# Local attention on one Trainium2 core: the output projection once for a half, the softmax division one step earlier, and the value transfers ahead of the exchanges in SyncE's order

## The chip, the cores and the metric

The kernel runs on one core of one Trainium2 chip. The metric is device time in microseconds, from the first to the last instruction of a launch with what lies around it; smaller is better. The engines of a core are TensorE (PE; its weight loads are PEld), VectorE (DVE), ScalarE (ACT), GpSimd (POOL) and SyncE (SP), which here issues the transfers. Each works through its own instructions in order and waits on semaphores for the others.

## The reference, cut to what matters

Two layers of attention and feed-forward work on x of shape (8, 512, 128). The change touches the first feed-forward block only: six layers (DEPTH) of local attention followed by a small gated feed-forward, each with its own weights.

```python
def attn_layer(x, Wqkv, qs, ksc, Wo):          # x: shifted tokens, 8 x 512 x 128
    q, k, v = split(x @ Wqkv)                  # 16 heads of 64
    q = l2norm(q) * qs
    k = l2norm(k) * ksc
    q = q * cos * scale + rotate_half(q) * sin * scale
    k = k * cos * inv + rotate_half(k) * sin * inv
    sim = einsum(bq, bk2) * 8                  # windows of 32 queries, keys of this window and the one before
    attn = softmax(where(mask, -max, sim))
    out = einsum(attn, bv2)
    return out @ Wo                            # 1024 -> 128
for i in range(6):
    x = attn_layer(shift_tokens(x), ...) + x
    x = ffn_layer(shift_tokens(x), ...) + x
```

## The kernel before, in words

Everything is float32, with channels or keys on the partitions. The stream x of one stage lies in SBUF as m.xn, 128 channels by 4096 tokens, the same for all layers. A layer is two stages (local_attention, feed_forward), each closed by a barrier of all engines, inside a loop over the six layers.

In local_attention the work is cut into 16 halves: a half is one of the 8 batches with 8 of the 16 heads (4 pairs of heads, "pl"). A half has four items, t = 0 to 3, each 128 tokens of its 512. All engines walk through the same list of steps, one item a step; "step 2" below is a step with t = 2. While the items of half h are attended, the next half g = h + 1 is prepared, spread over the same four steps. One counter i names the item of a step, so item(i - 1) is the one before.

What a step holds on each engine, in the order of the code:

- TensorE: scores of item i (L905 adds the mask, L914 the products); turn of the first four probability matrices of item i - 1 (L929); project of item i - 2 (L956: the attended rows of that item through Wo, four products of 128 columns); in steps 0 and 1 a projection for half g (L850); turn of the second four (L929); sums of squares for the norms of g (L869) in steps 1 and 2; value products of item i - 1 in two parts (L946), with projections between; in step 3 the norms and their spreading (L878, L886, L898); last the value projection of g (L860), and in step 3 two projections of the half after.
- VectorE: the reciprocal of the row sums of item i - 1 (L671); the maximum of item i's scores (L659) and nm, that maximum times a norm (L664); the copy of the first turned four to SBUF (pt, L677); add, the projected rows of item i - 2 into m.xn (L683); rotary units of g, each two products of 512 columns (L614, L618), three units in steps 0 and 1, two in step 2; between the first unit and the others the copy of the second turned four; in step 3 the reciprocal norms (L628 to L648) and the scaling of the keys (L654).
- ScalarE: the copy of the attended rows of item i - 2 (L821); squares (L788); the copy of the values of g projected a step before, from PSUM to vst (L801); the exponentials of item i with their row sums (L811); in step 2 the roots of the norms (L794).
- GpSimd: the division of item i - 1's probabilities by their sums, in two parts (L724); the second sum of the rotary units (L734), which needs the exchanged product t; once in two halves the shifted input of the next batch (L716, L718).
- SyncE: for each rotary unit two transfers that exchange neighbouring partitions (t to t, L756); for each two items of values three transfers that lay them out by windows (vst to vb, L766 to L769).

Two places bind the engines together. The values' projection and the turned probabilities share a PSUM bank (pt_ps), so the first turn of a step waits until ScalarE has copied the values out. And ScalarE's copy of item 0's values waits until the transfers of the half before have landed. The bank of the attended rows (pv_ps) is also the projection's output (o_ps). Three banks (a_ps) go round in a ring for everything else of the preparation.

In feed_forward the weights w1 and w2 are loaded at the start, the next layer's attention weights behind them; at its end VectorE makes the rotary tables of the next layer from the fixed ones (rot0 to rot) with the layer's scales.

Of the kernel before, what the change touches and what calls it, by code (L numbers as in the profile page):

```python
# [8 lines left out]
ALU = mybir.AluOpType  # L9
# [545 lines left out]
def rotary_tables(dve, m):  # L555

    for i in range(4):
        last = dve.tensor_scalar(m.rot[:, i, :], m.rot0[:, i, :], m.qks[:, i // 2:i // 2 + 1],
                                 QK_SCALE if i < 2 else 1.0, ALU.mult, ALU.mult)
    return last  # L560


def local_attention(nc, m):
# [10 lines left out]
    with stage(nc, "loc", "xs", "a", "sq", "t2", "t1", "swap0", "swap1", "swap2", "sum", "ss", "sd", "nt", "rn", "mn",  # L574
# [3 lines left out]
        v_ps, o_ps = pt_ps, pv_ps[:, 0:P]  # L578
        scored = s_ps[:, :, 0:PH * KB]

        def ring(g, use):

            return a_ps[((NU + 2 + PH) * g + use) % 3]
# [24 lines left out]
        def _(dve):  # L608
# [11 lines left out]
            def reciprocal_norms(g):  # L620
# [5 lines left out]
                if g >= 2:  # L626
                    dve.wait_ge(s["exp"], KT * (g - 1))
                dve.reciprocal(m.rnl[:, g % 2, :, :, :],  # L628
                               ring(g, NU).rearrange("p (t c x) -> p t c x", t=KT, c=4)[:, :, :, 0:4])\
# [14 lines left out]
            def turned_parts(g):  # L644
# [3 lines left out]
                dve.tensor_copy(m.rnT, ring(g, NU + 1).bitcast(BF16)[0:6 * PH, 0:T]).then_inc(s["rtev"], 1)  # L648

            def scale(g, pl):  # L650
# [3 lines left out]
                dve.tensor_tensor(key, ring(g, NU + 2 + pl), key, ALU.mult).then_inc(s["unit"], 1)  # L654
# [24 lines left out]
            def add(i):  # L679
                h, t = divmod(i, KT)  # L680
                here = slice(h // 2 * T + t * P, h // 2 * T + (t + 1) * P)
                dve.wait_ge(s["wo"], i + 1)
                dve.tensor_tensor(m.xn[:, here], o_ps, m.xn[:, here], ALU.add).then_inc(s["out"], 1)  # L683

            for i, h, t, g in steps():
                units = UNITS[t] if g is not None else ()
                if item(i - 1):
                    row_sums(i - 1)
# [4 lines left out]
                if item(i - 2):  # L693
                    add(i - 2)
# [6 lines left out]
                for n in units[1:]:  # L701
                    rotary(g, n)
                if t == KT - 1 and g is not None:
                    turned_parts(g)
                    for pl in range(PH):
# [3 lines left out]
        def _(pool):  # L709
            def shifted(r):  # L710
# [3 lines left out]
                if r:  # L714
                    pool.wait_ge(s["sum"], NU * (2 * r - 1) + 7)
# [20 lines left out]
            adds = ((0,), (1, 2, 3), (4, 5, 6), (7,))  # L736
            shifted(0)
            for i, h, t, g in steps():
                if item(i - 1):
                    normed(i - 1, 0)  # L740
                    normed(i - 1, 1)
                if g is not None:
                    for n in adds[t]:
                        rotated(g, n)
                if t == 2 and h % 2 == 0 and h // 2 + 1 < B:
                    shifted(h // 2 + 1)

        @block.sync
        def _(sp):
# [32 lines left out]
        def _(act):  # L782
# [34 lines left out]
            def attended(i):  # L817
                act.wait_ge(s["pv"], 2 * i + 2)
                if i >= 2:
                    act.wait_ge(s["wo"], i - 1)  # L820
                act.activation(m.at[:, i % 2, :, :], pv_ps.rearrange("p (l q) -> p l q", l=PH), ACT.Copy)\  # L821
# [18 lines left out]
        def _(pe):  # L840
# [33 lines left out]
            def turn_norms(g):  # L874
                pe.wait_ge(s["sd"], g + 1)
                pe.wait_ge(s["t1"], NU * g + 6)
                for t in range(KT):
                    mm = pe.transpose(ring(g, NU)[:, t * P:(t + 1) * P], m.nrm[:, t * P:(t + 1) * P], m.ident)  # L878
                mm.then_inc(s["nt"], 1)

            def turn_parts(g):
                out = ring(g, NU + 1).bitcast(BF16)[0:6 * PH, 0:T]
                pe.wait_ge(s["part"], 3 * (g + 1))
                pe.wait_ge(s["t1"], NU * g + 7)
# [5 lines left out]
            def spread(g, pl):  # L890
                pe.wait_ge(s["rtev"], g + 1)
                if pl == 0:
                    pe.wait_ge(s["t1"], NU * g + 8)
# [4 lines left out]
                pe.matmul(ring(g, NU + 2 + pl), m.spread[:, pl, :], m.rnT, start=True, stop=True).then_inc(s["bc"], 1)  # L898
# [33 lines left out]
            def values(i, c):  # L932
                h, t = divmod(i, KT)
                pe.wait_ge(s["ptd"], 2 * i + c + 1)
                if c == 0:
                    if i:
                        pe.wait_ge(s["out"], i)
# [14 lines left out]
            def project(i):  # L952
                h, t = divmod(i, KT)
# [1188 lines left out]
```

## Time and profile before

| | |
|---|---|
| time, median of 3 runs | 6849.25 us (6843.86 to 6854.31) |
| time of the profiled execution | 6849.11 us |
| its span, first to last instruction | 6847.3 us |
| busy: PE, PEld, DVE, ACT, POOL | 81%, 46%, 54%, 52%, 31% of the span |
| mean granted clock of TensorE | 0.893 of full speed |

The profile is one execution. Busy time of matmuls is modelled and overlaps a little: the spacing of their starts is the better measure. A wait is the idle time of an engine in front of an instruction, put down to what released it. The granted clock has two levels, 1.2 and 2.4 GHz; the number shown for a stretch is their mean as a share of 2.4.

### The profile page before, as it was taken

Reading aid. Unit: us, or ns where it says so; the run is one execution under the profiler, and the core shown is the slowest. Engines: PE = TensorE matmul, PEld = TensorE weight load, DVE = VectorE, ACT = ScalarE, POOL = GpSimd, SP = SyncE. Lnnn points to the kernel's source line nnn. Section 1 sums busy time; section 2 is a strip of 40 time slices with the busy share of each in tenths; the row PEclk is TensorE's granted clock in tenths of the full one; section 3 lists DMA queues with packets and bytes.
Section 4 is the critical chain, followed back from the end, with each engine's and each line's share of the span. In section 5 each row is a group of like instructions: output and inputs, shape, how many; then the busy total and the mean of one; then the engine's idle time right before and its main releaser. Section 6 shows DMA issues by size and latency. Waiting matters only on the chain. (4 is left out here: it accounts for less than half of the span.)

```text
span 6847.3 us, 130201 instructions
## 1 busy us (share of the span) xinstructions
PE 5534.8 (81%) x47568; PEld 3126.3 (46%) x47568; DVE 3693.9 (54%) x7128; ACT 3584.0 (52%) x10253; POOL 2138.5 (31%) x2065
## 2 busy tenths in 40 slices
PE   7988888888888888888888888888888418989983
PEld 3224555355544555445553555445554204545562
DVE  4225665566655665556655666556655674434442
ACT  3775665465555665456654666556654105545530
POOL 0113443143322443144431434234430014344213
PEclk8998998899989998889998999899988659999996
DMA  0003222122222222132221222122220000000026
GB/s 18 1 16 95 89 86 77 51 90 86 86 63 63 89 89 79 39 93 91 90 69 55 86 88 87 60 74 86 89 83 28 1 30 1 1 3 1 1 87 74
DMA packets 263754, 409.78 MB, mean 60 GB/s; under 512 B 43506, under 2 KB 86025, under 8 KB 261920
## 3 DMA queue, kind: packets, MB, share of 16 engines
q1 hardware_dynamic: 258288, 393.53, 18.8%
q0 software_dynamic: 4784, 7.45, 1.3%
q8 instruction: 392, 6.42, 0.4%
q14 instruction: 290, 2.38, 0.1%
HBM read 46.82 MB, written 11.53 MB: 9 GB/s over the span
## 5 line engine op out<-in xcount | busy, mean ns | idle before, releaser
L811 ACT ACTIVATE pr<-banks,nm,rnl 128x96 f32<-128x96 f32 x3072 | 1276.9, 437 | 360.0 <-DVE nm L664 358.8
L850 PE MATMUL banks<-xs,wqkv 128*128 128x512 f32 x1536 | 913.2, 693 | 76.2 <-POOL xs L718 65.6
L659 DVE TENSOR_REDUCE mx<-banks 128x8 f32<-128x768 f32 x384 | 367.8, 958 | 983.8 <-PE banks L914 983.8
L929 PE MATMUL banks<-ident,pr 128*96 128x128 f32 x3072 | 511.7, 293 | 477.3 <-ACT vst L801 212.6
L734 POOL TENSOR_TENSOR xq<-xcsd,t 128x512 f32<-128x512 f32 x384 | 488.6, 1272 | 1157.3 <-DMA t<-t 1156.9
L724 POOL TENSOR_TENSOR pr<-pr,ri 128x384 f32<-128x384 f32 x768 | 619.0, 827 | 655.0 <-DVE ri L671 648.7
L788 ACT ACTIVATE sqs<-banks 128x512 f32<-128x512 f32 x768 | 453.7, 601 | 487.2 <-PE banks L850 486.5
L677 DVE COPY pt<-banks 96x512 f32<-96x512 f32 x768 | 523.0, 681 | 318.4 <-PE banks L929 318.3
L734 POOL TENSOR_TENSOR kz<-xcsd,t 128x512 f32<-128x512 f32 x384 | 488.0, 1271 | 631.3 <-DMA t<-t 577.0
L929 PEld LDWEIGHTS banks<-ident,pr 128*96 128x96 f32 x3072 | 346.5, 134 | 671.3 <-issue 432.1
L811 ACT ACTIVATION_READ_ACCUMULATOR pr<-banks,nm,rnl 128x1 f32 x3072 | 646.7, 211 | 0.0
L946 PEld LDWEIGHTS banks<-pt,vb 96*64 96x64 f32 x12288 | 423.5, 140 | 371.5 <-issue 195.8
L614 DVE TENSOR_TENSOR t<-banks,rot 128x512 f32<-128x512 f32 x768 | 521.7, 679 | 86.3 <-ACT sqs L788 85.3
L946 PE MATMUL banks<-pt,vb 96*64 96x64 f32 x12288 | 517.4, 231 | 25.7 <-DVE pt L677 25.4
L618 DVE TENSOR_TENSOR xcsd<-banks,rot 128x512 f32<-128x512 f32 x768 | 520.4, 678 | 0.0
L821 ACT ACTIVATE at<-banks 128x512 f32<-128x512 f32 x384 | 229.2, 597 | 506.1 <-PE banks L946 499.8
L1179 POOL TENSOR_TENSOR pr<-pr,ri 128x256 f32<-128x256 f32 (+3 forms) x256 | 320.6, 1255 | 505.7 <-DVE ri L1215 505.7
L956 PE MATMUL banks<-at,wo 128*128 128x128 f32 x3072 | 459.7, 299 | 4.2 <-ACT at L821 4.2
L860 PE MATMUL banks<-wqkv,xs 128*128 128x512 f32 x768 | 461.9, 686 | 0.0
L956 PEld LDWEIGHTS banks<-at,wo 128*128 128x128 f32 x3072 | 423.2, 213 | 5.5 <-ACT at L821 5.0
L850 PEld LDWEIGHTS banks<-xs,wqkv 128*128 128x128 f32 x1536 | 287.4, 217 | 288.0 <-issue 130.8
L1265 ACT ACTIVATE pr<-banks,nm 128x512 f32<-128x512 f32 (+3 forms) x512 | 265.3, 523 | 264.1 <-DVE nm L1208 263.7
(287 smaller groups left out, 8816.8 us busy)
## 6 DMA issues: line engine op xcount, KB each, us to landing
t<-t SPq DMA_DIRECT2D x1536, 128.0 KB, 2.2
vb<-vst SPq DMA_DIRECT2D x192, 384.0 KB, 4.2
vb<-vst SPq DMA_DIRECT2D x192, 256.0 KB, 3.5
vb<-vst SPq DMA_DIRECT2D x96, 128.0 KB, 4.1
wqkv<-p_Wqkv SPq DMA_DIRECT2D x7, 1536.0 KB, 6.9
wup<-p_wup SPq DMA_DIRECT2D x16, 512.0 KB, 4.2
vb<-vst SPq DMA_DIRECT2D x96, 64.0 KB, 3.8
wdn<-p_wdn SPq DMA_DIRECT2D x16, 256.0 KB, 4.4
```

Of the source, the lines that this page charges most:

```text
L614: dve.tensor_tensor(m.t2[:, u % 3, :], ring(g, n), m.rot[:, 2 * z + 1, :], ALU.mult)\
L618: dve.tensor_tensor(m.t1[:, u % 4, :], ring(g, n), m.rot[:, 2 * z, :], ALU.mult).then_inc(s["t1"], 1)
L677: dve.tensor_copy(m.pt[0:KB, c, :], pt_ps[0:KB, :]).then_inc(s["ptd"], 1)
L724: pool.tensor_tensor(probs, probs, m.ri[:, i % 2, 4 * c:4 * c + 4].unsqueeze(2).to_broadcast([P, 4, KB]), ALU.mult).then_inc(s["norm"], 1)
L734: pool.tensor_tensor(out, m.t1[:, u % 4, :], m.t3[:, u % 3, :], ALU.add).then_inc(s["sum"], 1)
L788: act.activation(m.sqs[:, u % 6, :], ring(g, n), ACT.Square).then_inc(s["sq"], 1)
L811: last = act.activation(m.pr[:, i % 2, pl, a, :], s_ps[:, a, pl * KB:(pl + 1) * KB], ACT.Exp, bias=m.nm[:, i % 2, 2 * pl + a:2 * pl + a + ...
L850: pe.matmul(ring(g, n), m.wqkv[:, col:col + P], m.xs[:, g // 2 % 2, :], start=True, stop=True)\
L860: pe.matmul(v_ps, m.xs[:, g // 2 % 2, t * P:(t + 1) * P], m.wqkv[:, at:at + PH * P], start=True, stop=True)\
L929: mm = pe.transpose(pt_ps[0:KB, k * P:(k + 1) * P], m.pr[:, i % 2, 2 * c + k // 2, k % 2, :], m.ident)
L946: mm = pe.matmul(pv_ps[a * HDL:(a + 1) * HDL, pl * P + u * QB:pl * P + (u + 1) * QB], m.vb[0:KB, h % 2, 2 * t + u, hd * HDL:(hd + 1) * HDL ...
L956: mm = pe.matmul(o_ps, m.wo[:, place(h, pl), :], m.at[:, i % 2, pl, :], start=(pl == 0), stop=(pl == PH - 1), skip_group_check=True)
```

## The change

Five things are done to the stage of local attention.

1. project works on a whole half: four products of 512 columns instead of four of 128 for each item. It stands in step 2 of the next half, between the two turns. ScalarE collects the attended rows of four items in m.at; add is one instruction of 512 columns a half, behind the first pt copy of step 2. The projection's output goes into the ring of three banks, which gets one more use for each half (NU + 3 + PH).
2. The reciprocal of the row sums and the division belong to the item of the same step: VectorE does the reciprocal behind its second rotary unit (in step 2 behind the first, in step 3 ahead of the scaling), GpSimd the division between its rotary sums.
3. SyncE issues the three value transfers of a step ahead of all exchanges of that step.
4. GpSimd makes the shifted input in step 0 instead of step 2.
5. Memory for the longer m.at: the weights w1 and w2 of the feed-forward lie where the probabilities (m.pr) were, and the fixed rotary tables are loaded again for each layer into m.rot, which is then scaled in place.

```diff
-            for i in range(-KT, NI + 2):
+            for i in range(-KT, NI + KT - 1):
...
-            def add(i):
-                h, t = divmod(i, KT)
-                here = slice(h // 2 * T + t * P, h // 2 * T + (t + 1) * P)
-                dve.wait_ge(s["wo"], i + 1)
-                dve.tensor_tensor(m.xn[:, here], o_ps, m.xn[:, here], ALU.add).then_inc(s["out"], 1)
+            def add(h):
+                here = slice(h // 2 * T, (h // 2 + 1) * T)
+                dve.wait_ge(s["wo"], h + 1)
+                dve.tensor_tensor(m.xn[:, here], ring(h + 2, NU), m.xn[:, here], ALU.add).then_inc(s["out"], 1)
...
                 units = UNITS[t] if g is not None else ()
-                if item(i - 1):
-                    row_sums(i - 1)
+                early = 2 if t < 2 else 1
                 if item(i):
                     negmax(i)
                 if item(i - 1):
                     probs_t(i - 1, 0)
-                if item(i - 2):
-                    add(i - 2)
+                if t == 2 and h >= 1:
+                    add(h - 1)
...
-                for n in units[1:]:
+                for n in units[1:early]:
                     rotary(g, n)
                 if t == KT - 1 and g is not None:
                     turned_parts(g)
+                if item(i):
+                    row_sums(i)
+                for n in units[early:]:
+                    rotary(g, n)
...
-            adds = ((0,), (1, 2, 3), (4, 5, 6), (7,))
+            before_probs, behind_probs = ((), (1, 2), (4, 5), (7,)), ((0,), (3,), (6,), ())
...
                 units = UNITS[t] if g is not None else ()
-                for n in units[0:1]:
-                    swapped(g, n)
                 if before(i) and before(i)[1] % 2:
                     values_moved(before(i)[0], before(i)[1] - 1)
-                for n in units[1:]:
+                for n in units:
                     swapped(g, n)
...
-            def project(i):
-                h, t = divmod(i, KT)
-                pe.wait_ge(s["atev"], i + 1)
+            def project(h):
+                g = h + 2
+                pe.wait_ge(s["atev"], KT * (h + 1))
+                if g < NH:
+                    pe.wait_ge(s["t1"], NU * g + 6)
                 for pl in range(PH):
-                    mm = pe.matmul(o_ps, m.wo[:, place(h, pl), :], m.at[:, i % 2, pl, :], start=(pl == 0),
-                                   stop=(pl == PH - 1), skip_group_check=True)
+                    mm = pe.matmul(ring(g, NU), m.wo[:, place(h, pl), :], m.at[:, h % 2, pl, :], start=(pl == 0),
+                                   stop=(pl == PH - 1))
...
-                if item(i - 2):
-                    project(i - 2)
+                if t == 2 and h >= 1:
+                    project(h - 1)
...
-        nexts = attention_loads(m, d, layer + 1)
+        nexts = [(m.rot, d["c_rot"])] + attention_loads(m, d, layer + 1)
```

How the order of instructions moves, at three places. Line numbers behind the change are those of its own file.

GpSimd, one half in the middle of a layer, from the last rotary sum of a half's step 3 on (xq and kz are rotated queries and keys, summed from the two products xcsd and t; pr<-pr,ri is the division). Before:

```order
L734 TENSOR_TENSOR kz<-xcsd,t_1 128x512
L724 TENSOR_TENSOR pr<-pr,ri 128x384 x2
L734 TENSOR_TENSOR xq<-xcsd,t_1 128x512
L724 TENSOR_TENSOR pr<-pr,ri 128x384 x2
L734 TENSOR_TENSOR kz<-xcsd,t_1 128x512
L734 TENSOR_TENSOR xq<-xcsd,t_1 128x512
L734 TENSOR_TENSOR kz<-xcsd,t_1 128x512
L724 TENSOR_TENSOR pr<-pr,ri 128x384 x2
L734 TENSOR_TENSOR xq<-xcsd,t_1 128x512
L734 TENSOR_TENSOR kz<-xcsd,t_1 128x512
L734 TENSOR_TENSOR xq<-xcsd,t_1 128x512
L724 TENSOR_TENSOR pr<-pr,ri 128x384 x2
```

Behind the change:

```order
L740 TENSOR_TENSOR kz<-xcsd,t_1 128x512
L730 TENSOR_TENSOR pr<-pr,ri 128x384 x4
L740 TENSOR_TENSOR xq<-xcsd,t_1 128x512
L740 TENSOR_TENSOR kz<-xcsd,t_1 128x512
L740 TENSOR_TENSOR xq<-xcsd,t_1 128x512
L730 TENSOR_TENSOR pr<-pr,ri 128x384 x2
L740 TENSOR_TENSOR kz<-xcsd,t_1 128x512
L740 TENSOR_TENSOR xq<-xcsd,t_1 128x512
L740 TENSOR_TENSOR kz<-xcsd,t_1 128x512
L730 TENSOR_TENSOR pr<-pr,ri 128x384 x2
L740 TENSOR_TENSOR xq<-xcsd,t_1 128x512
```

The divisions of steps 0, 1 and 2 each have one sum fewer ahead of them: the sums of units 0, 3 and 6 now follow the division (the x4 is the division of step 3 and that of step 0).

VectorE, one step 2 in the middle of a layer (t_1 and xcsd are the two products of a rotary unit, ri the reciprocal of the row sums, xn the add). Before:

```order
L671 RECIPROCAL ri<-rsum 128x8
L659 TENSOR_REDUCE mx<-banks 128x8
L664 TENSOR_TENSOR nm<-mx,rnl 128x8
L677 COPY pt<-banks 96x512
L683 TENSOR_TENSOR xn<-banks,xn 128x128
L614 TENSOR_TENSOR t_1<-banks,rot 128x512
L618 TENSOR_TENSOR xcsd<-banks,rot 128x512
L677 COPY pt<-banks 96x512
L614 TENSOR_TENSOR t_1<-banks,rot 128x512
L618 TENSOR_TENSOR xcsd<-banks,rot 128x512
```

Behind the change:

```order
L660 TENSOR_REDUCE mx<-banks 128x8
L665 TENSOR_TENSOR nm<-mx,rnl 128x8
L678 COPY pt<-banks 96x512
L683 TENSOR_TENSOR xn<-banks,xn 128x512
L615 TENSOR_TENSOR t_1<-banks,rot 128x512
L619 TENSOR_TENSOR xcsd<-banks,rot 128x512
L678 COPY pt<-banks 96x512
L672 RECIPROCAL ri<-rsum 128x8
L615 TENSOR_TENSOR t_1<-banks,rot 128x512
L619 TENSOR_TENSOR xcsd<-banks,rot 128x512
```

The add is four times as wide, and the rotary units and the second pt copy stand behind it; the reciprocal has moved from the next step's head to the place ahead of the last unit.

TensorE, the same step 2 from its scores on (pr turned by ident is L929, at with wo the projection, sqs the sums of squares, pt with vb the value products, the last the value projection). Before:

```order
L914 MATMUL banks<-kz,xq 64x96 x16
L929 MATMUL banks<-ident,pr 96x128 x4
L956 MATMUL banks<-at,wo 128x128 x4
L929 MATMUL banks<-ident,pr 96x128 x4
L869 MATMUL banks<-sqs,heads 32x512 x4
L946 MATMUL banks<-pt,vb 64x64 x16
L860 MATMUL banks<-wqkv,xs 128x512
```

Behind the change:

```order
L920 MATMUL banks<-kz,xq 64x96 x16
L935 MATMUL banks<-ident,pr 96x128 x4
L964 MATMUL banks<-at,wo 128x512 x4
L935 MATMUL banks<-ident,pr 96x128 x4
L875 MATMUL banks<-sqs,heads 32x512 x4
L952 MATMUL banks<-pt,vb 64x64 x16
L866 MATMUL banks<-wqkv,xs 128x512
```

The projection of step 2 is four times as wide; from steps 0, 1 and 3 it is gone.

## Rows read from the trace of the kernel before

**Rows 1.** Window over fifteen halves of layer 1: us, busy by engine, clock, DMA.

```profile
core 0: us, PE busy (x) PEld busy (x) DVE busy (x) ACT busy (x) POOL busy (x), PEclk, DMA share, GB/s
1343.30:1970.70 627.40, 526.19 (x5642) 316.09 (x5641) 387.26 (x761) 383.25 (x1244) 253.85 (x253) 0.93 0.29 88
```

**Rows 2.** TensorE's waits over the run: us in total, times, longest.

```profile
PE banks L929 <- ACT vst L801: 212.6, 109, 3.5
PE banks L929 <- POOL pr L724: 169.8, 78, 3.8
```

**Rows 3.** Windows: steps 0 to 3 of one half, then another half's step 3.

```profile
1506.31:1514.58 8.27, 8.15 (x92) 5.01 (x90) 6.31 (x12) 6.63 (x22) 1.57 (x2) 1.00 0.29 79
1514.58:1525.28 10.70, 9.14 (x99) 5.16 (x98) 6.49 (x12) 6.04 (x21) 5.66 (x6) 1.00 0.43 151
1525.28:1533.10 7.82, 6.36 (x93) 4.10 (x92) 5.97 (x10) 4.87 (x18) 3.72 (x5) 1.00 0.16 54
1533.10:1548.45 15.35, 12.40 (x102) 7.78 (x100) 7.01 (x17) 7.99 (x23) 6.73 (x8) 0.78 0.23 64
2206.62:2217.87 11.25, 9.10 (x101) 5.71 (x100) 7.08 (x17) 7.98 (x23) 5.00 (x6) 1.00 0.33 87
```

**Rows 4.** TensorE in order of time, same half: start, us, what [idle before].

```profile
1506.31 0.49 PE L905 MATMUL banks<-mlocal,ident 128*128 128x384 bf16 x2
...
1508.19 1.06 PE L956 MATMUL banks<-at,wo 128*128 128x128 f32 x8
1509.08 1.02 PE L850 MATMUL banks<-xs,wqkv 128*128 128x512 f32 x2
1509.94 0.60 PE L929 MATMUL banks<-ident,pr 128*96 128x128 f32 x4
...
1512.14 0.69 PE L946 MATMUL banks<-pt,vb 96*64 96x64 f32 x16
1512.76 1.12 PE L850 MATMUL banks<-xs,wqkv 128*128 128x512 f32 x2
...
1517.45 0.61 PE L929 MATMUL banks<-ident,pr 128*96 128x128 f32 x4 [1.56 <-ACT vst L801]
...
1536.52 0.69 PE L929 MATMUL banks<-ident,pr 128*96 128x128 f32 x4 [2.10 <-POOL pr L724]
```

**Rows 5.** ScalarE and SyncE's queue in order of time, steps 0 and 1.

```profile
1511.43 0.67 SPq L766 DMA_DIRECT2D vb<-vst  x1
...
1512.07 0.23 ACT L811 ACTIVATION_READ_ACCUMULATOR pr<-banks,nm,rnl 128x1 f32 x1
...
1516.71 0.60 ACT L801 ACTIVATE vst<-banks 128x512 f32<-128x512 f32 x1 [2.19 <-DMA vb<-vst]
```

**Rows 6.** GpSimd in order of time, steps 2 and 3.

```profile
1527.47 1.27 POOL L734 TENSOR_TENSOR kz<-xcsd,t 128x512 f32<-128x512 f32 x1
1532.85 1.27 POOL L734 TENSOR_TENSOR xq<-xcsd,t 128x512 f32<-128x512 f32 x1 [4.10 <-DMA t<-t]
...
1535.63 1.61 POOL L724 TENSOR_TENSOR pr<-pr,ri 128x384 f32<-128x384 f32 x2
```

**Rows 7.** VectorE in order of time, steps 0 and 2.

```profile
1508.68 0.17 DVE L664 TENSOR_TENSOR nm<-mx,rnl 128x8 f32<-128x8 f32 x1
1508.77 0.68 DVE L677 COPY pt<-banks 96x512 f32<-96x512 f32 x1
1509.37 0.28 DVE L683 TENSOR_TENSOR xn<-banks,xn 128x128 f32<-128x128 f32 x1
...
1511.96 0.68 DVE L618 TENSOR_TENSOR xcsd<-banks,rot 128x512 f32<-128x512 f32 x1
...
1527.65 1.12 DVE L664 TENSOR_TENSOR nm<-mx,rnl 128x8 f32<-128x8 f32 x1
...
1529.49 0.67 DVE L614 TENSOR_TENSOR t<-banks,rot 128x512 f32<-128x512 f32 x1
```

**Rows 8.** Window over the feed-forward stage of layer 0, columns as in rows 1.

```profile
1212.00:1325.00 113.00, 97.43 (x250) 44.87 (x251) 55.22 (x98) 45.14 (x59) 1.46 (x3) 0.86 0.09 28
```

**Rows 9.** DMA issues of the page: engine, count, KB each, us to landing.

```profile
wqkv<-p_Wqkv SPq DMA_DIRECT2D x7, 1536.0 KB, 6.9
```

More of the change, by code:

```diff
@@ L557, in rotary_tables @@
     for i in range(4):
-        last = dve.tensor_scalar(m.rot[:, i, :], m.rot0[:, i, :], m.qks[:, i // 2:i // 2 + 1],
+        last = dve.tensor_scalar(m.rot[:, i, :], m.rot[:, i, :], m.qks[:, i // 2:i // 2 + 1],
                                  QK_SCALE if i < 2 else 1.0, ALU.mult, ALU.mult)
@@ L653, in scale @@
                 dve.wait_ge(s["sum"], NU * g + 2 * pl + 2)
-                dve.tensor_tensor(key, ring(g, NU + 2 + pl), key, ALU.mult).then_inc(s["unit"], 1)
+                dve.tensor_tensor(key, ring(g, NU + 3 + pl), key, ALU.mult).then_inc(s["unit"], 1)
             def negmax(i):
@@ L704, in _ @@
                     turned_parts(g)
+                if item(i):
+                    row_sums(i)
+                for n in units[early:]:
+                    rotary(g, n)
+                if t == KT - 1 and g is not None:
                     for pl in range(PH):
@@ L713, in shifted @@
                     pool.wait_ge(s["v"], 2 * KT * (r - 1))
-                if r:
-                    pool.wait_ge(s["sum"], NU * (2 * r - 1) + 7)
+                if r >= 2:
+                    pool.wait_ge(s["norm"], 2 * KT * (2 * r - 2))
+                elif r:
+                    pool.wait_ge(s["sum"], NU)
                 pool.tensor_copy(m.xs[0:half, r % 2, :], m.xn[0:half, r * T:(r + 1) * T]).then_inc(s["xs"], 1)
@@ L734, in rotated @@
                 pool.tensor_tensor(out, m.t1[:, u % 4, :], m.t3[:, u % 3, :], ALU.add).then_inc(s["sum"], 1)
-            adds = ((0,), (1, 2, 3), (4, 5, 6), (7,))
+            before_probs, behind_probs = ((), (1, 2), (4, 5), (7,)), ((0,), (3,), (6,), ())
             shifted(0)
             for i, h, t, g in steps():
[L739 to L745, printed above, removed]
-                    shifted(h // 2 + 1)
+                if t == 0 and h % 2 == 0 and 0 <= h and h // 2 + 1 < B:
+                    shifted(h // 2 + 1)
+                for n in before_probs[t] if g is not None else ():
+                    rotated(g, n)
+                if item(i):
+                    normed(i, 0)
+                    normed(i, 1)
+                for n in behind_probs[t] if g is not None else ():
+                    rotated(g, n)
         @block.sync
@@ L891, in spread @@
                 pe.wait_ge(s["rtev"], g + 1)
-                if pl == 0:
-                    pe.wait_ge(s["t1"], NU * g + 8)
+                if pl == 0 and g >= 2:
+                    pe.wait_ge(s["out"], g - 1)
                 if pl == 1:
@@ L897, in spread @@
                     pe.wait_ge(s["unit"], PH * g + 1)
-                pe.matmul(ring(g, NU + 2 + pl), m.spread[:, pl, :], m.rnT, start=True, stop=True).then_inc(s["bc"], 1)
+                pe.matmul(ring(g, NU + 3 + pl), m.spread[:, pl, :], m.rnT, start=True, stop=True).then_inc(s["bc"], 1)
             def scores(i):
@@ L936, in values @@
                     if i:
-                        pe.wait_ge(s["out"], i)
+                        pe.wait_ge(s["atev"], i)
                     if t == 0:
@@ L1940, in build @@
                     m.t1 = m.xcsd
+                    w12 = m.pr.rearrange("p b l a k -> p (b l a k)")
+                    m.w1 = w12[:, 0:2 * DIN]
+                    m.w2 = w12[:, 2 * DIN:2 * DIN + 3 * D].rearrange("p (k d) -> p k d", k=3)
                     m.hid, m.ge, m.xsh = m.t2, m.t3[:, 0:2, :], m.vst[:, 0:2, :]
@@ L2035, in start_local @@
     with stage(nc, "start", "loaded", "made") as (block, s):
[L2036 removed]
+        loads = [(m.rot, d["c_rot"])] + attention_loads(m, d, 0)
         @block.sync
```

29 lines of the change are left out of this document (13 added, 16 removed).

## The prediction

> **What bounds the kernel now.** I began with a window over one layer's local attention, to see how much of the program the changed code is. The loop runs once a layer, six times; in layer 1 its first fifteen halves take 627.4 us, 41.83 us each, at a mean granted clock of 0.93 [rows 1]. Six loops of sixteen halves are over half of the span. Then I read the waits of TensorE, summed over the run. TensorE runs its stream in order, and no other engine is as full (526 of these 627 us, the next 387), so a wait of TensorE moves the end of a half one for one. Two entries at line 929, the turning of the probabilities, stand out [rows 2]: 212.6 us for the copy of the values (vst, ScalarE) and 169.8 us for the division on GpSimd (pr). Together 382 us, 4.0 us for each of 96 halves.
>
> Last I took one half apart, by windows of its four steps [rows 3] and in order of time [rows 4]. Step 0 is 8.27 us with TensorE busy 8.15. Step 1 is 10.70 with 1.56 of waiting for vst; ScalarE's copy itself sits 2.19 us until the transfers of the half before have landed, and SyncE issued the first of these at 1511.43, 5.1 us into step 0 [rows 5], behind an exchange that waits for VectorE. Step 2 is 7.82, busy 6.36. Step 3 is 15.35: TensorE waits 2.10 us for the division, which GpSimd starts at 1535.63, because a rotary sum ahead of it waited 4.10 us for an exchange [rows 6]. After that the granted clock goes down: 0.78 over the step, so part of it ran at 1.2 instead of 2.4 GHz, and TensorE's busy time is 12.40 us. The same step of another half, at clock 1.00, has 9.10 [rows 3]. The fallen clock costs 3.3 us there. In step 1 a wait of 1.56 was followed by no fall [rows 3, 4].
>
> **What each part does, step by step.** Times below are from the start of a step's scores; the row at 1506.31 is that zero for step 0 [rows 4].
>
> *Value transfers first in SyncE's order.* ScalarE's copy of step 0 is done before the exponentials, 1.3 us in; from then on the transfers can go. That is 3.7 us earlier than now, so they land before the copy of step 1 asks for them, whose wait is 2.19 us [rows 5]. Nothing delays that copy then but the value projection, and TensorE's 1.56 in step 1 goes. The exchanges now stand behind three issues of some 0.7 us [rows 5]; the first exchange needs VectorE's product, which is not there before 3.7 us, so they lose nothing.
>
> *Division in the step of the exponentials.* Today the division of step 2 stands behind three sums; afterwards behind two, and the third, which waits for the late exchange, follows it. The reciprocal can go when the exponentials are done, 1512.30 or 6.0 us into the step [rows 5], and the division (two of 0.8 us [rows 6]) is then over at about 7.95, before the next step has made its scores. The 2.10 goes. In steps 0 and 1 VectorE comes to the reciprocal when its second rotary unit ends (1511.96 + 0.68, 6.33 us in; 6.13 without the add [rows 7]), so it stalls nothing there.
>
> *Rows out once for a half.* Four projections of 8 passes of 128 columns become one of 8 passes of 512. The small one takes 0.89 us (1508.19 to 1509.08), a 512-column projection in two passes 0.86 (1509.08 to 1509.94) [rows 4]. So 0.89 goes from each step and 4 x 0.86 = 3.43 comes into step 2: 3.56 against 3.43, a gain of 0.13 us a half. By the rows a pass costs what its columns cost, 0.11 and 0.43 us. The Trainium skill, "TensorE: Matmul & The Clock Gate", section "Back-to-back issue gap", gives a sustained 81 ns at 128 columns and 131 ns at 512; by that the wide form would cost 0.40 of the small ones, an estimate of 1.4 us instead of 3.43, and the rows here disagree with it.
>
> What goes was also a filler. In steps 0 and 1 TensorE did the projection while VectorE took the maximum, made nm and copied the first turned pair, which ends at 3.14 us (1508.77 + 0.68 [rows 7]). Without it TensorE comes to the second turn at 2.75 and waits until 3.28. The small add (0.28 us, about 0.2 of it not overlapped [rows 7]) is gone too, so the second rotary unit ends at 6.13; the projection behind it starts at 6.2, and the next scores 1.82 later (1512.76 to 1514.58 [rows 3, 4]): **step 0 becomes 8.0**, from 8.27; 0.89 taken out, 0.25 gained. **Step 1**: 10.70 - 1.56 - 0.89 + 0.54 = **8.8**.
>
> **Step 2** gets worse. TensorE: scores and first turn until 1.88 us (1508.19 [rows 4]), then 3.43 of projection, 5.3. VectorE has the add of a whole half (0.68, as its other 512-wide ones) behind the first copy and ahead of the rotary unit and the second copy. It waits until 5.6, when the last results are there, adds until 6.24, does the two products until 7.44, the copy until 8.12, and TensorE's second value product waits for that copy: 8.12 + 0.1, then 0.62 (1512.14 to 1512.76 [rows 4]) and 0.96 for the value projection, **9.8** against 7.82.
>
> **Step 3**: work 9.10 - 0.89 = 8.2. Waits: 0.95 for the first copy, which nothing but the 0.4 of turning the norms fills now, and some 1.05 in four pieces for reciprocals, second copy and the scaling of the keys; 2.0 together, near the 11.25 - 9.10 that the step at full clock has [rows 3]. **10.2**, against 15.35 or 11.25.
>
> Sum without anything else: 8.0 + 8.8 + 9.8 + 10.2 = 36.8 against 41.83. Two things come on top.
>
> *A held nm.* The little multiply comes 2.4 us into a step. At 1527.65 it took 1.12 us, ending as GpSimd's sum of 1527.47 (1.27 us) ended; with no sum beside it, at 1508.68, it took 0.17 [rows 6, 7]. Where are sums now at that time? From the end of a rotary product to its sum it is 2.69 us (1529.49 + 0.67 to 1532.85 [rows 6, 7]). In step 3 the last sum so runs from about 1.7 to 3.0: nm is held 0.6 us in each half. In step 0 the division ends at 7.95, and sums of 1.25 follow without a gap, at 9.2 and 10.45; nm of step 1 comes at 8.0 + 2.4, just where two of them meet. So it is nothing or 1.25; I take half.
>
> *The clock.* With pauses up to 1.5 us left in step 3, between the 1.56 without a fall and the 2.10 with one, I take a fall in step 3 of every other half (half of 3.3, 1.65) and in one of seven steps 1 (0.5). 36.8 + 0.6 + 0.6 + 1.65 + 0.5 = 40.15 a half, 1.68 less than 41.83; 90 halves, -151 us. The last half of a layer has no other work beside the wide projection (+1.1), and the loop's end waits for 3.43 + 0.68 instead of 0.89 + 0.28 (+2.9): 4 us in each of six layers, +24.
>
> The rotary tables' reload, 1 MB more in the feed-forward's queue, lies beside a stage of some 113 us in which the DMA engines are 0.09 busy [rows 8]; the weights that moved into the probabilities' place load when they loaded before. Both at nothing; uncovered the tables would be some 5 us a layer (1.5 MB land in 6.9 [rows 9]). 6849 - 151 + 24 = **6720 us**, from the profiled execution's 6849.1; the median of the runs is 6849.25.
>
> **The rivals.**
> *Little is held and the clock stays up* (chance 0.20): 36.8 + 0.8 = 37.6, 4.2 less for 90 halves, 6490. For it: the removed wait of 2.10 was the last thing ahead of a fall. Against: step 3 still pauses five times.
>
> *The filler is missed and the clock falls as often as now* (0.17, slower). One mechanism, the order of nm and sum: if in step 1 the sum begins just ahead of nm, its 1.25 opens a pause of 1.8 us in TensorE; with the pauses of step 3 the clock falls in nine of ten steps 3 (3.0) and in a third of the steps 1 (1.15). 36.8 + 0.6 + 1.25 + 3.0 + 1.15 = 42.8, 1.0 more for 90 halves and +24: 6960. It decides from 41.6 on, that is, where holding and clock cost over 4.8 us a half. The Trainium skill, "SBUF — State Buffer", section "Who interferes with whom", has the reason for the holding: a VectorE instruction with two SBUF inputs and a GpSimd one that reads SBUF exclude each other, and the first to start keeps the other out. By that rule, the trace agrees (1.12 for 0.17 us).
>
> *The waits only change their names* (0.07): what steps 1 and 3 win goes into step 2 (+2.0) and the clock; 6849.
>
> *A wide pass costs what a small one costs* (0.03): 8 x 0.11 instead of 3.43, 2.5 us for 90 halves off my case, 6490. The rows 0.11 and 0.43 speak against it. The Trainium skill's figures, cited above, go half of that way.
>
> **How the numbers follow.** My case has 0.53, and its own range is 6630 to 6810. The range for all reaches down to the better rival (6480) and up to 6900, over no change and halfway to the slow case; this leaves out about 0.18. A difference within 0.2% (14 us) can't be told from none. Faster: 0.51 of mine + 0.20 + 0.03 = 0.74; same 0.08; slower 0.18.
>
> **What would show it.** In the profile after: no wait of TensorE for vst at the first turn, and ScalarE's wait for vb gone; next to none for the division; the value transfers issued 1.4 us into step 0; steps of 8.0, 9 to 10, 9.8 and 10 to 13 us; in step 2 VectorE's wide add waiting over 2 us for the projection, and a new wait for pt at the second value product; the wide projection in passes of 0.43 us. I am wrong if the wide add finds its projection done, if the clock falls in step 3 as often as now, or if nm is held in most steps 1.

## The result and the profile after

The changed kernel takes 6582.0 us, the median of 4 runs (6577.87 to 6597.22), against 6846.56 for 4 runs of the kernel before on the same chip: ratio 0.9621, interval 0.9602 to 0.964. It is faster by 265 us; 129 were forecast. 6582 lies inside the range for all cases (6480 to 6900), below the one of the likeliest case (6630 to 6810).

The profiled execution took 6577.87 us. Fifteen halves of layer 1, from the first scores on, as in [rows 1]:

```profile
1296.97:1868.94 571.97, 504.65 (x5290) 266.75 (x5289) 382.80 (x717) 384.55 (x1244) 252.43 (x252) 0.97 0.31 96
```

A half takes 38.13 us (571.97 / 15) instead of 41.83, the clock is 0.97 instead of 0.93, and TensorE has 21.5 us less of busy time although it multiplies as much: a part of the gain is the clock. The four steps of one half, then two steps 3 of other halves, columns as in [rows 3]:

```profile
1334.80:1342.80 8.00, 7.50 (x84) 4.03 (x82) 6.11 (x11) 6.45 (x22) 1.61 (x2) 1.00 0.51 140
1342.80:1352.11 9.31, 8.39 (x91) 4.19 (x90) 6.49 (x11) 6.14 (x21) 6.38 (x6) 1.00 0.31 116
1352.11:1361.58 9.47, 8.95 (x94) 4.74 (x92) 6.03 (x10) 6.58 (x20) 4.17 (x5) 1.00 0.44 125
1361.58:1372.20 10.62, 8.35 (x94) 4.79 (x92) 7.17 (x16) 6.46 (x20) 5.48 (x7) 1.00 0.07 26
...
1473.61:1485.89 12.28, 10.00 (x93) 5.43 (x92) 7.17 (x16) 6.46 (x20) 4.27 (x5) 0.86 0.06 23
1513.37:1526.59 13.22, 11.40 (x93) 5.91 (x92) 7.14 (x16) 6.49 (x20) 5.53 (x7) 0.74 0.06 21
```

Step 3 still comes in two kinds, 10.6 us at full clock and 12 to 13 where the clock falls. TensorE's waits over the run (us in total, times, longest), to be held against [rows 2]:

```profile
PE banks L935 <- DVE pt L678: 295.0, 294, 2.0
...
PE banks L952 <- DVE pt L678: 74.6, 195, 0.5
```

The two waits of [rows 2], 382 us together, are gone from the list's head (of that for the division 10.5 us are left). What TensorE waits for at the turn now is VectorE's first pt copy, where the small projection used to lie. TensorE around two second turns (steps 0 and 3) and in step 2, in order of time (start, us, what, idle before):

```profile
1338.08 0.61 PE L935 MATMUL banks<-ident,pr 128*96 128x128 f32 x4 [0.38 <-DVE pt L678]
...
1353.83 3.60 PE L964 MATMUL banks<-at,wo 128*128 128x512 f32 x8
1357.27 0.60 PE L935 MATMUL banks<-ident,pr 128*96 128x128 f32 x4
...
1360.00 0.69 PE L952 MATMUL banks<-pt,vb 96*64 96x64 f32 x16 [0.53 <-DVE pt L678]
...
1365.40 0.61 PE L935 MATMUL banks<-ident,pr 128*96 128x128 f32 x4 [1.51 <-DVE pt L678]
```

The wide projection takes 3.44 us (1353.83 to 1357.27), the forecast 3.43. The same half in SyncE's queue and on ScalarE, GpSimd and VectorE:

```profile
1336.11 0.67 SPq L773 DMA_DIRECT2D vb<-vst  x1
```

```profile
1343.00 0.60 ACT L806 ACTIVATE vst<-banks 128x512 f32<-128x512 f32 x1 [0.26 <-PE banks L866]
```

```profile
1341.11 1.61 POOL L730 TENSOR_TENSOR pr<-pr,ri 128x384 f32<-128x384 f32 x2 [10.60 <-DVE ri L672]
...
1344.43 1.26 POOL L740 TENSOR_TENSOR kz<-xcsd,t 128x512 f32<-128x512 f32 x1
```

```profile
1345.17 0.55 DVE L665 TENSOR_TENSOR nm<-mx,rnl 128x8 f32<-128x8 f32 x1
...
1357.47 0.69 DVE L683 TENSOR_TENSOR xn<-banks,xn 128x512 f32<-128x512 f32 x1 [1.66 <-PE banks L964]
```

The value transfers go 1.3 us into step 0, and ScalarE's copy of step 1 waits for TensorE's product alone, no longer for a transfer [rows 5]. The division is over at 1342.72, before the next step begins. nm, which stands beside a sum here, ends as that sum ends (1345.72 and 1345.69). The add waits 1.66 us for the projection.

For all six layers I took each step's length from the starts of the scores, and as fallen those steps in which the granted clock was at its lower level. The means, over the 90 halves that prepare a next one:

| step | before | after | without a fall, after | fallen, before and after |
|---|---|---|---|---|
| 0 | 8.20 | 7.93 | 7.96 | |
| 1 | 11.91 | 9.56 | 9.56 | 34 and 0 of 90 |
| 2 | 7.22 | 9.34 | 9.36 | |
| 3 | 14.55 | 11.47 | 10.48 | 82 and 37 of 90 |

By the records of the granted clock, 40 of the 82 falls of step 3 before begin 3.2 to 5.2 us into the step, at the end of the wait for the division or soon behind it, and 42 from 7.7 us on, in the stretch of the norms and behind it. The 37 after begin 5.4 to 8.6 us in. These counts, and those below, are of one profiled execution of each kernel.

The last half of a layer prepares none: its steps 0 to 2 take 22.39 us together for 19.16, the wide projection in step 2 being 2.85 of it. From the first to the last scores of a layer, the last half with them, the six loops lose 302.6 us. Between the last scores of layer 0 and the first of layer 1 there are 154.44 us for 148.87; this and its like give 31.4 us back, which leaves the 271.2 between the profiled executions.

### The profile page after: what moved, and what is told of

The parts are those of the page before. It is cut to its first block and busy times, and to the rows that moved or that the text cites. A ratio compares the mean times of both kernels' runs of the same rounds, so it can differ in the third digit from the quotient of the medians.

```text
span 6576.1 us, 125347 instructions
## 1 busy us (share of the span) xinstructions
PE 5439.9 (83%) x45264; PEld 2819.6 (43%) x45264; DVE 3681.7 (56%) x6840; ACT 3589.0 (55%) x10253; POOL 2129.2 (32%) x2065
## 5 line engine op out<-in xcount | busy, mean ns | idle before, releaser
L856 PE MATMUL banks<-xs,wqkv 128*128 128x512 f32 x1536 | 863.0, 659 | 75.7 <-POOL xs L724 66.2
L935 PE MATMUL banks<-ident,pr 128*96 128x128 f32 x3072 | 488.7, 283 | 319.1 <-DVE pt L678 295.0
L952 PE MATMUL banks<-pt,vb 96*64 96x64 f32 x12288 | 540.5, 233 | 74.6 <-DVE pt L678 74.6
L935 PEld LDWEIGHTS banks<-ident,pr 128*96 128x96 f32 x3072 | 312.8, 128 | 585.3 <-issue 539.0
L856 PEld LDWEIGHTS banks<-xs,wqkv 128*128 128x128 f32 x1536 | 273.2, 206 | 280.4 <-issue 120.6
L964 PE MATMUL banks<-at,wo 128*128 128x512 f32 x768 | 362.2, 616 | 4.2 <-ACT at L827 4.2
L1216 DVE TENSOR_REDUCE nm<-banks 128x2 f32<-128x256 f32 (+3 forms) x256 | 210.9, 824 | 260.7 <-PE banks L1358 260.7
L920 PE MATMUL banks<-kz,xq 64*64 64x96 f32 x12288 | 351.1, 253 | 0.0
```

What stands on the lines that cost most here:

```text
L856: pe.matmul(ring(g, n), m.wqkv[:, col:col + P], m.xs[:, g // 2 % 2, :], start=True, stop=True)\
L935: mm = pe.transpose(pt_ps[0:KB, k * P:(k + 1) * P], m.pr[:, i % 2, 2 * c + k // 2, k % 2, :], m.ident)
L952: mm = pe.matmul(pv_ps[a * HDL:(a + 1) * HDL, pl * P + u * QB:pl * P + (u + 1) * QB], m.vb[0:KB, h % 2, 2 * t + u, hd * HDL:(hd + 1) * HDL ...
```

## The experiments

All times are medians; the kernel before took 6842 to 6853 beside them.

**Value transfers first, alone** (from the kernel before):

```diff
-                for n in units[0:1]:
-                    swapped(g, n)
                 if before(i) and before(i)[1] % 2:
                     values_moved(before(i)[0], before(i)[1] - 1)
-                for n in units[1:]:
+                for n in units:
                     swapped(g, n)
```

> The kernel before with one part of the change: SyncE issues the value transfers ahead of the exchanges. Theory (each removed wait of TensorE is worth itself and the fall of the clock behind it): ScalarE's wait for vb and TensorE's for vst in step 1 go (some 195 of 212.6 us), and the clock no longer falls in step 1; step 1 goes from 11.9 us to about 9.3, step 3 stays at 14.5: 90 x 2.6 = 235 us less, 6610 us. Rival (the gain of the whole change comes from the wide projection): only the wait itself goes or is filled by the next one, 6700 to 6850 us.

6575.73, ratio 0.9611 (0.9579 to 0.9644): one move in SyncE's order gives as much as the whole change. Step 1 goes from 11.91 to 9.59 and its clock never falls (0 of 90 for 34). Step 3 gets 0.66 us shorter, with falls in 65 of 90 for 82, but keeps its wait, 210.3 us in all:

```profile
PE banks L927 <- POOL pr L724: 210.3, 116, 4.1
```

**Division alone** (from the kernel before: the reciprocal behind the second rotary unit, the division of the same step's item ahead of one sum less):

```diff
-            adds = ((0,), (1, 2, 3), (4, 5, 6), (7,))
+            before_probs, behind_probs = ((), (1, 2), (4, 5), (7,)), ((0,), (3,), (6,), ())
...
+                if item(i):
+                    row_sums(i)
```

> The kernel before with one part of the change: reciprocal and division in the step of the exponentials, with GpSimd's new order of sums and shifted inputs. Theory: the 169.8 us wait for the division in step 3 goes, a wait of about 1 us for vst takes its place there, and the clock falls in fewer steps 3: 14.5 us to about 12, 90 x 2.5 = 225 us less, 6620 us; step 1 stays at 11.5 to 12. Rival (wide projection): 6750 to 6850 us.

6762.33, 0.9896 (0.9859 to 0.9934): a miss, and it lies in the clock. The wait for the division goes, and at its place TensorE waits some 1 us for the values, as expected: 212.6 in [rows 2] becomes 279.2, of which 195 are step 1's, as before, and 84 stand in step 3, 0.93 us a half. A later wait, for VectorE's parts of the norms, grows to 97.3 us in step 3, from 72.9. One step 3:

```profile
PE banks L936 <- ACT vst L808: 279.2, 180, 3.6
...
1505.82 0.61 PE L936 MATMUL banks<-ident,pr 128*96 128x128 f32 x4 [0.94 <-ACT vst L808]
...
1510.36 0.39 PE L893 MATMUL banks<-ident,parts 128*24 128x128 bf16 x4 [1.55 <-DVE parts L641]
```

Step 3 only goes from 14.55 to 13.87, and its clock falls in 76 of 90. All 76 falls begin 7.2 us or more into the step: the early falls went with the wait for the division, but these steps then fall later.

**Both orders, small projections kept:**

> The kernel before with both new orders and the projection left at once for an item. Theory: the small projections are a filler that costs nothing in steps 0, 1 and 3, the wide one costs 2.5 us in step 2: steps of 8.3, 9.5, 7.2 and 11.5, about 36.7 us a half against 38.1 of the whole change, so about 6450 us, faster than the whole change. Rival (the wide projection gives a gain of its own): slower than the whole change, 6600 to 6700 us.

6446.92, 0.943 (0.9398 to 0.9462), the expected time, and 135 us faster than the whole change. Steps: 8.20, 9.73, 7.21, 12.15. Against the changed kernel step 2 is 2.13 shorter, steps 0, 1 and 3 together 1.12 longer: 1.0 us a half, where 1.4 were expected. What the expectation had left out made up for it: from the last scores of layer 0 to the first of layer 1 it is 148.3 us here, as in the kernel before, and 154.44 in the changed one.

That step 3 is 0.68 longer than in the changed kernel has a reason in the profile. TensorE waits for the values' copy at its first turn, and ScalarE makes that copy behind the roots of the norms (nrm), which end 1.1 us into this step 3 (it begins at 1407.97):

```profile
1410.21 0.61 PE L934 MATMUL banks<-ident,pr 128*96 128x128 f32 x4 [0.92 <-ACT vst L806]
```

```profile
1408.40 0.69 ACT L799 ACTIVATE nrm<-banks,zcol 128x512 f32<-128x512 f32 x1
...
1409.46 0.60 ACT L806 ACTIVATE vst<-banks 128x512 f32<-128x512 f32 x1
```

In the half of the changed kernel shown above the same roots end at 1360.66, before its step 3 begins at 1361.58:

```profile
1359.97 0.69 ACT L799 ACTIVATE nrm<-banks,zcol 128x512 f32<-128x512 f32 x1
```

That wait is 83.4 us over the run here and 3.7 us there. The longer step 2 of the wide projection covers the roots and so gives back a part of what it costs.

**Wide projection alone** (from the kernel before: parts 1 and 5 of the change):

```diff
+                if t == 2 and h >= 1:
+                    project(h - 1)
```

> The kernel before with the wide projection alone, old orders of SyncE, VectorE's reciprocal and GpSimd. Theory: step 0 8.0, step 1 11.5, step 2 9.5, step 3 13.8, some 42.8 us a half: slower than before, 6900 to 6980 us. Rival: faster than before, 6600 to 6750 us.

6859.9 (10 runs), 1.002 (1.0003 to 1.0037): slower by hardly more than can be told, not by 50 to 130. Step 2 grows by 2.1 as in the changed kernel, but step 3 loses 2.0: its clock falls in 46 of 90 instead of 82, and the steps without a fall are shorter too (10.17, for 11.96 in the eight of the kernel before). What the lost filler costs here, where the other two waits stand, was not taken apart.

**The wide add later** (from the changed kernel):

```diff
-                if t == 2 and h >= 1:
-                    add(h - 1)
...
                 if item(i - 1):
                     probs_t(i - 1, 1)
+                if t == 2 and h >= 1:
+                    add(h - 1)
```

> The changed kernel with one move: in step 2 VectorE's wide add stands behind the second pt copy, so that the rotary unit and the copy no longer wait for the wide projection. If TensorE's waits for the copy at the second value product of step 2 (47.3 us over the run, 0.51 in a half) are what the add's wait costs, step 2 goes from 9.47 to about 8.95 and the run to 6535. If the rotary units that now come 2 us earlier only wait later (the banks' ring, the exchange), the time stays at 6582 within 0.3%.

6527.72, 0.9527 (0.9501 to 0.9554), 54 us off: step 2 goes from 9.34 to 8.62, 0.72 for the 0.52 expected, while steps 3 fall 49 times instead of 37. What the copy and the rotary unit waited for behind the add was on the path.

**The maximum in PSUM** (from the changed kernel; the reduction writes this view of the bank, and the multiply reads it):

```diff
+        mx = s_ps[:, 0, PH * KB:PH * KB + 2 * PH].rearrange("p (l a) -> p l a", a=2)
```

> The changed kernel with the maximum of the scores written to free columns of their own PSUM bank instead of SBUF, so that the multiply to nm has one input in SBUF and not two. If nm is held by GpSimd's sums because both of its inputs lie in SBUF, as the prediction had it, nm takes 0.2 us or less everywhere (means now 0.76 in step 1, 0.40 in step 2, 0.51 in step 3), the exponentials and the first pt copy come 0.4 to 0.6 us earlier, and the run goes to about 6500. If the holding has another cause (GpSimd writes SBUF, or the read of rnl alone is enough), nm stays at those means and the time at 6582.

6503.39, 0.9495 (0.947 to 0.952), 79 us off. VectorE's groups for nm, of the changed kernel and of this one (busy us in all, mean ns):

```profile
L665 DVE TENSOR_TENSOR nm<-mx,rnl 128x8 f32<-128x8 f32 x384 | 176.1, 459 | 13.3
```

```profile
L666 DVE TENSOR_TENSOR nm<-banks,rnl 128x8 f32<-128x8 f32 x384 | 63.8, 166 | 13.1
...
1347.81 0.17 DVE L666 TENSOR_TENSOR nm<-banks,rnl 128x8 f32<-128x8 f32 x1
```

```profile
1347.22 1.27 POOL L741 TENSOR_TENSOR kz<-xcsd,t 128x512 f32<-128x512 f32 x1 [0.40 <-DMA t<-t]
```

nm now takes 0.17 in the middle of a sum that began 0.6 us ahead of it. With one input in SBUF it is not held: all 384 take 0.17. The clock takes some of this back: steps 3 fall 63 times instead of 37, the others are 0.3 us shorter (10.14).

**Both orders and the maximum in PSUM:**

> The two orders (value transfers first, division in the step of the exponentials) with the small projections kept, which took 6446.9, and the maximum in PSUM as in the run beside it. If held nm costs there what it costs in the changed kernel, some 0.8 us a half, 6365. If TensorE's small projection covers the holding, as the prediction said of the filler, less is gained: 6420 to 6447.

6358.64, 0.9286 (0.9263 to 0.931): 88 us less than both orders alone. The small projection does not cover the held nm; that alternative falls.

**An idle product in the pause of step 3** (from the changed kernel):

```diff
                     turn_norms(g)
+                    if item(i):
+                        pe.matmul(n_ps, m.wqkv[:, 0:P], m.xs[:, g // 2 % 2, :], start=True, stop=True)
```

> The changed kernel with one more product of 512 columns in step 3, behind the turned norms, where TensorE waits for the first pt copy; its result is not used. If the clock falls in step 3 because of the pause there, the falls go from 37 of 90 steps to fewer than 15 at 1.0 us a half, and the run to about 6510, although 0.86 us of work is added in each half. If the falls come from the later pauses of the step or the pause is no condition, the falls stay and the run is 6582 or, with the work added where TensorE did not wait, up to 6640.

6525.84, 0.9527 (0.9502 to 0.9552): 56 us faster with more work. Falls 16 of 90 for 37; steps without a fall stay (10.45 and 10.48), so the product is hidden and the gain is the clock's. In the changed kernel 21 of the 37 falls begin less than 6.25 us into the step, here none does.

**More work ahead of the scores:**

```diff
-                for a in range(2):
+                for a in (0, 1, 0, 1, 0, 1) if t == KT - 1 else (0, 1):
                     pe.matmul(scored[:, a, :], m.ident16, m.mlocal[:, 1 if t else 0, :], start=True, stop=False,
```

> The changed kernel with the two mask products of step 3's scores made three times instead of once (each time from the start, so the scores are the same): some 1.0 us more work for TensorE in step 3, as much as the idle product of the run that took 6525.8, but ahead of the scores, where TensorE doesn't wait. If that run gained because the pause before the second turn was filled, the clock goes on falling in about 37 of 90 steps 3 and the run gets longer by its work, 96 times 1.0: 6680. If any more work in step 3 keeps the clock up, the falls go to about 16 and the run to 6620.

6647.93, 0.9715 (0.9691 to 0.974): 66 us slower, falls in 45 of 90. The added products take 0.65 us (1.07 for 0.42 from the first mask product to the first scores), less than the 1.0 that was meant and than the idle product's 0.86. Steps without a fall are only 0.12 longer (10.60), so most of the loss is the clock's. More work in the step does not by itself keep the clock up; it counts where it lies.

**The three repairs of the wide form together:**

> The changed kernel with the three repairs together: the wide add behind the second copy, the maximum in PSUM, the idle product in step 3. If they cost apart from each other, their gains add up (54 + 79 + 56) and the run takes 6393. If shorter steps bring more falls of the clock, as the maximum in PSUM did (63 of 90 steps 3 for 37), less is left: 6440.

6456.06, 0.942 (0.9396 to 0.9444): 126 us off, not 189. Falls in 80 of 90 steps 3. The wide projection with its three repairs is no faster than the two orders without it (6446.92), and 97 us behind them with the same maximum in PSUM (6358.64).

**The idle product in the best kernel so far** (both orders, maximum in PSUM):

> The two orders, the small projections and the maximum in PSUM, which took 6358.6, and one idle product of 512 columns in step 3 between scores and first turn, where TensorE waits 0.94 us for the copied values in each half; its result is not used. If the pauses of step 3 are what the clock falls behind, the falls go from 68 of 90 steps to fewer than 30, at 1.7 us each: about 6280. If the later pauses of the step are enough for a fall, no change or, with the work added, up to 6400.

6358.11 against 6358.64: nothing, and falls in 68 of 90 as before. One step 3 cut 8.00 us in, without and with the product (columns as in [rows 3]):

```profile
1463.81:1471.81 8.00, 6.13 (x94) 4.47 (x92) 5.71 (x15) 7.39 (x22) 4.40 (x6) 1.00 0.09 34
1471.81:1476.76 4.95, 4.67 (x7) 1.89 (x8) 1.92 (x4) 0.60 (x1) 1.98 (x3) 0.66 0.01 3
```

```profile
1457.64:1465.64 8.00, 7.06 (x96) 4.76 (x94) 5.70 (x15) 7.37 (x22) 4.46 (x6) 1.00 0.09 35
1465.64:1470.59 4.95, 4.68 (x8) 1.84 (x9) 1.91 (x4) 0.60 (x1) 1.95 (x3) 0.66 0.02 3
```

TensorE is busy 0.93 us more in the first part, the pause is full, and the clock falls all the same, 8.6 and 9.0 us into these two steps. All 68 falls begin 7.7 to 9.5 us in without the product, 8.1 to 9.5 with it. What stands ahead of that place are three short waits, of 0.48, 0.29 and 0.44 us, at the narrow products of the norms (24 columns or 24 rows) and a value product between them. In the step with the idle product:

```profile
1463.35 0.39 PE L892 MATMUL banks<-ident,parts 128*24 128x128 bf16 x4 [0.48 <-DVE parts L642]
1464.03 0.69 PE L952 MATMUL banks<-pt,vb 96*64 96x64 f32 x16 [0.29 <-DVE pt L678]
1464.65 0.82 PE L904 MATMUL banks<-rnT,spread 24*128 24x512 bf16 x3
1465.91 0.37 PE L904 MATMUL banks<-rnT,spread 24*128 24x512 bf16 x1 [0.44 <-DVE kz L655]
```

**The value projection into the last of these waits** (from both orders with the maximum in PSUM):

```diff
-                    for pl in range(PH):
+                    for pl in range(PH - 1):
                         spread(g, pl)
                 if made:
                     v_proj(g, t)
+                if made and t == KT - 1:
+                    spread(g, PH - 1)
```

> The two orders, the small projections and the maximum in PSUM, which took 6358.6, with the value projection of step 3 moved ahead of the last spread of the norms, where TensorE waits 0.44 us for the scaled keys in each half; no work is added. The wait's own worth is 90 times 0.44 less what the product behind it may wait anew: 6320 to 6335. If the short waits late in step 3 are what its clock falls behind (falls in 68 of 90 steps, beginning 8 to 9 us in, just behind them), they also get fewer, at 1.7 us each: below 6300. If the clock falls as often as before, 6320 or above.

6281.86, 0.9176 (0.9152 to 0.9201), the fastest of all, 300 us below the changed kernel. TensorE at that place:

```profile
1447.11 0.82 PE L904 MATMUL banks<-rnT,spread 24*128 24x512 bf16 x3
1447.86 1.12 PE L866 MATMUL banks<-wqkv,xs 128*128 128x512 f32 x2
1448.91 0.38 PE L904 MATMUL banks<-rnT,spread 24*128 24x512 bf16 x1
```

The wait of 0.44 is gone and the steps without a fall are 0.17 shorter (10.93 for 11.10), but the falls go from 68 to 31 of 90, and those left begin 7.7 to 8.4 us in, where they had begun as late as 9.5: of the 0.91 us by which the mean step 3 gets shorter, the clock is by far the larger part.

## Why the prediction was right in sign and half in size

Right were the two waits of [rows 2]: the changed kernel has neither. Alone, the transfers' order takes the wait for the values out of step 1; the division's order leaves 0.93 us of step 3's wait, for the values, which in these runs goes only where the wide projection makes step 2 longer, a part that the prediction did not see. Right were the cost of the wide projection by its columns (3.44), step 0 (8.0), step 2 as a loss, the filler that is missed at the first pt copy (0.38 for the forecast 0.53 in step 0, 1.51 for 0.95 in step 3), the add's wait in step 2 and the new wait for pt at the second value product, and the cause of the held nm. On the width of a pass, the sustained 131 ns at 512 columns of the Trainium skill, "TensorE: Matmul & The Clock Gate", section "Back-to-back issue gap", does not hold for these float32 products: 8 passes take 3.44 us, 0.43 each.

The step that failed is the sum's term for **the clock**, "a fall in step 3 of every other half (half of 3.3, 1.65) and in one of seven steps 1 (0.5)". By step, forecast and measured mean:

| | forecast, with its parts | measured |
|---|---|---|
| step 0 | 8.0 | 7.93 |
| step 1 | 8.8 + 0.6 held + 0.5 clock = 9.9 | 9.56 |
| step 2 | 9.8 | 9.34 |
| step 3 | 10.2 + 0.6 held + 1.65 clock = 12.45 | 11.47 |
| sum | 40.15 | 38.30 |

Of the 1.85 us that lie between, the clock is 1.16: in step 3 it costs 0.99 (11.47 less the 10.48 without a fall), in step 1 nothing (0 of 90 fall), 0.99 for 2.15. The number of falls was nearly right in step 3 (37 of 90 for half of them). Their price was not: a fallen step is 2.4 us longer (12.87 and 10.48), not 3.3. The 3.3 was read from one pair of steps in [rows 3]; over all steps 3 of the kernel before it is 2.8 (14.80 for the fallen, 11.96 for the eight others). Two fallen steps 3 of the changed kernel, those shown above, cut 5.50 us in:

```profile
1473.61:1479.11 5.50, 3.94 (x67) 2.79 (x65) 3.95 (x10) 4.26 (x14) 2.66 (x3) 1.00 0.12 48
1479.11:1485.89 6.78, 6.06 (x26) 2.64 (x27) 3.23 (x7) 2.20 (x8) 1.61 (x2) 0.75 0.01 2
1513.37:1518.87 5.50, 3.94 (x67) 2.79 (x65) 3.95 (x10) 4.30 (x14) 2.70 (x3) 1.00 0.13 48
1518.87:1526.59 7.72, 7.46 (x26) 3.12 (x27) 3.19 (x7) 2.19 (x8) 2.83 (x4) 0.56 0.01 2
```

Up to there the clock is full; the fall lies in what is left, and TensorE's busy time grows by 1.65 and 3.05 us over the 8.35 of the step without a fall shown above, as the clock stays down for a shorter or a longer part of it. The falls of step 1 had no row behind their number; all 34 went with the wait for vst, in the run with the transfers alone too. The scale by which the prediction counted falls, a pause of 1.56 us without one and of 2.10 with one, fits step 1 of the kernel before: none of its 44 waits under 1.95 us had a fall in it or behind it in the step, 34 of the 46 longer ones had one. It does not fit step 3, where 42 of the 82 falls begin 7.7 us in or later, long after the wait for the division.

The rest, 0.69 us, are smaller terms: 0.46 in step 2, where the add begins 5.36 us in and not 5.6 (9.47 in the half shown), 0.32 in step 3 at full clock (10.48 for 10.2 + 0.6) and 0.07 in step 0, less 0.16 in step 1 (9.56 for 8.8 + 0.6). The held nm was put at 1.2 a half and is 1.23 (0.63, 0.24 and 0.36 us in steps 1, 2 and 3), but that is in part luck: in step 1 nm takes longer than 0.3 us in 67 of 90, which the prediction had named as a sign that it is wrong, and it is held there for anything up to 1.13 us, not for nothing or 1.25. Taking the holding away gave 79 us, 0.87 for each of 90 halves, with more falls against it.

Over the 90 halves the kernel gains 322 us where 151 were forecast. The other side of the sum was too low, 51 us for 24: 3.2 us more in the last half of a layer, not 1.1, and 5.6 us more from loop to loop, not 2.9. The 5.6 belong to the wide form, since with the wide projection alone it is 153.4 us there. The reload of the tables lands 7.4 us after issue and the attention weights 9.1 instead of 6.9 [rows 9]:

```profile
wqkv<-p_Wqkv SPq DMA_DIRECT2D x7, 1536.0 KB, 9.1
...
rot<-c_rot SPq DMA_DIRECT2D x7, 1024.0 KB, 7.4
```

Whether these loads are a part of the 5.6 us was not tried.

Of the rivals, "little held and the clock stays up" has the nearer time, 6490, but not the mechanism: nm is held 0.63 us in the mean step 1 (0.80 less 0.17), and 37 steps 3 fall. "The filler is missed and the clock falls as often" is half there. The filler is missed, and it costs: the two orders without the wide projection take 135 us less. The clock does not fall as often.

What stays open is what decides a fall. In the changed kernel work in the longest pause took falls away (37 to 16) and work ahead of the scores did not; in the kernels with the maximum in PSUM the first pause, filled or not, made no difference, and the order of the products around the last short wait did (68 to 31). So the length of the longest wait, by which the prediction counted, is not the measure; what is, no run here settles.

## What to carry to other kernels

Try the cheapest part of a change alone: here the order of three transfers alone gave as much as all five parts, and the wide projection took 135 us from what two reorderings give. Before gathering small products into one, look at what each of them fills, and at what the longer step then covers. Where a wait of TensorE goes, price the clock by the place in the stage where it falls, from rows at both levels, and try a dense product among the short waits of a chain of small ones (77 us here).

## What the runs showed of the hardware

- The clock fell to its lower level, in 68 of 90 steps 3 of one kernel, behind waits of no more than 0.5 us at narrow products (0.48, 0.29 and 0.44 us; in the step shown with a mean clock of 0.66 in the last 4.95 us, with TensorE busy 7.06 of the 8.00 us ahead).
- A VectorE multiply that took up to 1.3 us beside GpSimd's sums ran in 0.17 beside them as soon as one of its two inputs lay in PSUM. The Trainium skill, "SBUF — State Buffer", section "Who interferes with whom", says that a VectorE instruction with at most one SBUF input, outside the 2-port modes, does not contend with GpSimd; the run agrees, 166 ns in the mean for 459.
- One idle product made a kernel 56 us faster, and the same product made another one neither faster nor slower.
